# Where tokens, FFN rows and scan rows begin in SBUF: two unused tiles in a two-layer macaron block

**Trace summary.** The page is one execution under the profiler, slowest core; times in us unless marked ns, Lnnn a source line. Parts: engine busy times, 40 slices in busy tenths (PEclk is TensorE's granted clock), DMA queues, the critical chain, the costliest instruction groups (busy, mean ns, idle before and its releaser), DMA issues.

```text
span 193.6 us, 4360 instructions; the slowest of 8 cores (193.1 to 193.6 us)
## 1 busy us (share of the span) xinstructions
PE 188.0 (97%) x1542; PEld 177.2 (92%) x1542; DVE 147.3 (76%) x460; ACT 95.2 (49%) x265; POOL 77.8 (40%) x94
## 2 busy tenths in 40 slices
PE   7999999999999999999999999999999989999993
PEld 5889998999898999999999999999988777999992
DVE  1388777889698768958879867889878966667853
ACT  3265644640640343552467747657475421667550
POOL 5110594001031066947755854146441511254620
PEclk9999999999999999999999999999999999999999
DMA  5999633000000014442000000000000000000000
GB/s 113 191 317 314 237 108 112 2 0 0 3 2 3 0 36 132 107 110 59 0 0 3 0 0 3 2 2 3 0 0 3 0 0 5 0 0 2 3 0 27
DMA packets 5383, 9.20 MB, mean 48 GB/s; under 512 B 754, under 2 KB 2162, under 8 KB 5362
## 3 DMA queue, kind: packets, MB, share of 16 engines
q1 hardware_dynamic: 5074, 8.83, 16.1%
q10 hardware_dynamic: 288, 0.10, 0.2%
HBM read 8.80 MB, written 0.13 MB: 46 GB/s over the span
## 4 chain that ended last, share of the span: by engine, by line
PE 94%; DVE 2%; issue 1%; POOL 1%; ACT 0%; DVEq 0%; POOLq 0%
PE bank L411 89%; PE bank L1333 3%; PE bank L559 1%; PE bank L626 0%; DVE x_own L1366 0%; POOL rstd L460 0%; ACT gw L1077 0%; DVE x_own L1348 0%; PE bank L751 0%; PE bank L554 0%; PE bank L548 0%; DVE fired L1087 0%; DVE stats L501 0%; PE bank L769 0%; DVE x_own L1107 0%
## 5 line engine op out<-in xcount | busy, mean ns | idle before, releaser
L411 PE MATMUL bank<-xT_hi,w_hi 128*128 128x256 f32 x162 | 49.0, 302 | 0.0
L1265 ACT ACTIVATE hid<-bank,cols 128x256 f32<-128x256 f32 x96 | 38.6, 475 | 18.5 <-PE bank L411 18.3
L411 PE MATMUL bank<-xT_lo,w_hi 128*128 128x256 f32 x162 | 45.6, 281 | 0.0
L411 PE MATMUL bank<-xT_hi,w_lo 128*128 128x256 f32 x162 | 45.5, 281 | 0.0
L1284 POOL TENSOR_TENSOR h_lo<-hid,h_hi 128x512 fp32r<-128x512 f32 x21 | 30.8, 1467 | 35.5 <-DVE h_hi L1274 35.5
L411 PEld LDWEIGHTS bank<-xT_hi,w_hi 128*128 128x128 f32 x162 | 30.6, 189 | 0.2 <-issue 0.2
L411 PEld LDWEIGHTS bank<-xT_hi,w_lo 128*128 128x128 f32 x162 | 30.7, 190 | 0.0
L411 PEld LDWEIGHTS bank<-xT_lo,w_hi 128*128 128x128 f32 x162 | 30.5, 188 | 0.0
L411 PE MATMUL bank<-idle_rows 128*128 128x256 bf16 x209 | 28.6, 289 | 1.2 <-POOL idle_rows L1585 1.1
L1159 ACT ACTIVATE s_buf<-bank 128x256 f32<-128x256 f32 x44 | 16.9, 384 | 25.9 <-PE bank L411 25.6
L1274 DVE CAST h_hi<-hid 128x512 fp32r<-128x512 f32 x44 | 22.9, 528 | 7.7 <-PE bank L411 4.3
(11 more groups left out here) (184 smaller groups left out, 331.7 us busy)
## 6 DMA issues: line engine op xcount, KB each, us to landing
raw<-in_w SPq DMA_DIRECT2D x16, 256.0 KB, 3.0
rows<-in_rows SPq DMA_DIRECT2D x1, 836.5 KB, 10.1
gw<-in_w SPq DMA_DIRECT2D x1, 512.0 KB, 8.1
w_down<-in_w SPq DMA_DIRECT2D x1, 448.0 KB, 9.9
gw<-in_w SPq DMA_DIRECT2D x1, 384.0 KB, 7.6
gw<-in_wt SPq DMA_DIRECT2D x1, 320.0 KB, 9.1
x<-in_x SPq DMA_DIRECT2D x2, 128.0 KB, 3.2
gw<-in_w SPq DMA_DIRECT2D x2, 128.0 KB, 4.5
```

Of the source, the lines that this page charges most:

```text
L411: return nc.tensor.matmul(dst, lhsT, rhs, start=start, stop=stop)
L1265: nc.scalar.activation(half_of(hid[:, G % HIDS, :], k), half_of(UP[G % 2], k), ACT.Silu, bias=cols[:, t:t + 1]).then_inc(m_silu, 1)
```

**Timings so far.**

| | before |
|---|---|
| time, median of 3 runs | 196.03 us (195.79 to 196.05) |
| the profiled execution's own time | 195.42 us |
| its span, slowest core | 193.6 us (193.1 to 193.6 over 8 cores) |
| TensorE busy | 188.0 us, 97%, 1542 matmuls |
| VectorE (DVE) busy | 147.3 us, 76% |
| ScalarE (ACT) busy | 95.2 us, 49% |
| GpSimd (POOL) busy | 77.8 us, 40% |
| granted TensorE clock | 0.998 to 1.0 on all cores |
| DMA | 9.20 MB, mostly in the first 20 us and from 65 to 95 us |

**Computes.**

```python
x = x + 0.5 * _L0_ffn_ref(_layernorm(x))    # 8 experts, top 2, hidden 176: silu(x w_g) * (x w_u), w_d
x = x + _L0_attn_ref(_layernorm(x), ...)    # gated linear attention: a scan over 512 tokens
x = x + 0.5 * _L0_ffn_ref(_layernorm(x))
x = x + 0.5 * _L1_ffn_ref(_layernorm(x))    # 8 experts, top 2, hidden 512: silu(x w1 + b1) w2 + b2
x = x + _L1_attn_ref(_layernorm(x), ...)    # spiking attention, 16 heads of 8
x = x + 0.5 * _L1_ffn_ref(_layernorm(x))
```

```python
h = jax.nn.silu(jnp.einsum('td,edh->eth', flat_x, w1) + b1[:, None, :])
y = jnp.einsum('eth,ehd->etd', h, w2) + b2[:, None, :]
flat_out = jnp.einsum('etd,te->td', y, comb)
```

**Patch.** Two tiles that nothing reads or writes are declared: one of 72 f32 per partition (288 bytes) ahead of `x`, and one of 64 f32 per partition (256 bytes) ahead of `s_buf`. So the tiles from `x` to `gT` move up by 288 bytes in each partition, and those from `s_buf` on by 544 bytes. Every instruction, wait and order stays.

```diff
         neg_half, warm_in, warm_out = small[:, 0:3 * T], small[:, 3 * T:3 * T + 1], small[:, 3 * T + 1:3 * T + 2]
 
 
+        sb("to_line_of_x", [P, 72])
         x = sb("x", [P, TT, P])
         idle_rows = sb("idle_rows", [P, W], BF16)
         x_own = sb("x_own", [P, T, P])
...
         RING = 3
+        sb("to_line_of_hidden", [P, 64])
         s_buf = sb("s_buf", [P, 2, W])
         hid = sb("hid", [P, HIDS, 2 * W])
         h_hi = sb("h_hi", [P, RING, 2 * W], F32R)
```

**Predicted.** TensorE was taken to bound the kernel, with 94% of the chain of waits. The terms summed to 0 to -0.3 us in the likeliest case; the forecast was 195.8 us, 8 in 10 between 191.5 and 196.5.

**Outcome.** New time over old: 0.995, so faster.

The changed kernel takes 195.14 us (median of 10 executions, 194.51 to 196.06) against 196.06 us before (195.79 to 196.43, 10 executions). The ratio is 0.995, with a 95% interval from 0.9932 to 0.9968: faster by half a per cent, clear of the noise.

What follows compares the result with a forecast made beforehand.

Steps and rivals of the forecast that it cites:

- TensorE bounds the kernel: Whole kernel: 94% of the chain of waits is TensorE's work; DVE, ACT and POOL appear only in two short tails.
- DVE and the other engines don't care: Vector side: no visible price of the 32-byte offset; a gain could only be a few ns at a row's start.
- The 0.1 to 0.2 us that the sum allowed for DVE: Some 40 DVE instructions on the chain, a few ns each: a gain of at most 0.1 to 0.2 us.
- The f32 products show the price of a shifted row: About 250 full f32 TensorE products: 3 ns each, 0.7 us at most, most of it overlapped.
- the likeliest sum: Whole kernel: a change of 0 to -0.3 us in the likeliest case.
- The 275 and 278 ns that the step compared: f32 products: 275 ns with moving rows ahead of the shifted tiles (w0_down), 278 ns from one behind them (raw).
- Up to 12 ns a product is overhead: Some 750 products of 256 columns: start every 0.12 us against 107 ns; the excess may be weight exchange or alignment.
- one line in sixteen read twice: Same 750 products: 6.7 ns each, 5.0 us back, time 191.0 us; chance one in five.
- The assumption about the addresses: Tiles from the tokens on: rounding small tiles up to 32 bytes, they begin 32 bytes past a multiple of 64 before.
- The strongest way to slower: New addresses let TensorE reads collide with other engines' writes: 1 ns on each of 750 products, 196.8 us; slower 0.13.

Runs made afterwards that it cites:

- the one whose xT rows lie 96 bytes off: Changed kernel with four 32-byte pads that put only xT_hi, xT_lo, h_hi and h_lo back to 32 bytes past a multiple of 64; 197.77 us, ratio 1.0102.
- the kernel with the four pads: Kernel before plus four unused 32-byte tiles, so that only xT_hi, xT_lo, h_hi and h_lo begin at multiples of 64; 195.09 us, ratio 0.9942.

**Why the prediction held in its range and missed in its likeliest case.**

**The cause of the outcome.** The kernel became faster because TensorE's fp32r products of 256 columns follow one another faster: every 115.3 ns in the mean and not every 118.2 ns, 750 times. The pace depends on where the moving rows (`xT`, `h`) begin against the weight tiles that are loaded meanwhile, counted here within 128 bytes. With both at the same residue it is 119.4 ns, 32 bytes apart 118.2 ns, 64 bytes apart 115.3 ns, in the mean of one core's neighbouring products. The change raised the distance from 32 to 64 bytes. The proof is a pair of kernels with the moving rows at the very same addresses: with weights at the same residue 196.85 us (1.0047 of the kernel before), with the weights and the small tiles behind them moved by 64 bytes 194.24 us (0.9914). On the same chip as the latter, moving weights and rows together by 64 bytes left 196.74 us.

**TensorE bounds the kernel, so nothing but its pace and two tails can change: right.** Its share of the chain is 94% in both kernels.

**DVE and the other engines don't care: right.** DVE's 422 and 687 ns stayed to the nanosecond, and the two kernels that differ by 2.6 us leave all rows that these engines read and write behind `x` at the same addresses. The 0.1 to 0.2 us that the sum allowed for DVE are not there.

**The f32 products show the price of a shifted row, 3 ns at most, so the likeliest sum is 0 to -0.3 us: this step failed.** It took a comparison of one sort of product as a bound for another. Plain f32 products of 128 columns (`w_down`, `hid`) start every 111.5 ns before and every 111.3 ns in the changed kernel, near enough the same (111.3 to 111.7 ns in all eight kernels); fp32r products take 256 columns in almost the same time, and it is only their steps that the placement moved. (That they lack the slack which the f32 products have is a reading of this, not shown by a run.) The 275 and 278 ns that the step compared were also durations of overlapping instructions, which stayed equal where the steps changed. The gain was 0.9 us in the time and 1.6 us in the span of a core at full clock. So the range of 191.5 to 196.5 us held because it had room for 5 us of gain from a mechanism that isn't there, and what the forecast of 195.8 us had of the gain stood on terms that gave next to nothing.

**Up to 12 ns a product is overhead, of weight exchange or of alignment; one line in sixteen read twice would give 5.0 us back: the place was right, the mechanism and the size were not.** Of the 11.5 ns above 106.7 ns the change took 2.9. A line read twice for a start off a multiple of 64 would make every start at a multiple of 64 fast, and one unused tile of 96 bytes ahead of `x`, which puts all moving rows there, made the kernel slower, 196.85 us. The assumption about the addresses (32 bytes past a multiple of 64) was right, as the build shows, but it was half of what had to be counted: the weights' addresses were never looked at.

**The strongest way to slower, 1 ns on each of 750 products and 196.8 us: it didn't happen here, and happened almost to the number in the kernel with the tile of 96 bytes,** at 1.2 ns and 196.85 us. That it comes from TensorE's own two streams and not from other engines' writes is the reading that fits: moving the weights brings it about and takes it away, with the rows left where they are.

**What was given back.** Of 1.6 us in the span of a core at full clock, 0.9 us arrived in the time. In the ten executions of the changed kernel 40 core spans have a mean clock of 0.996 or more, with a median of 191.9 us, and 40 have less, with a median of 192.8 us; in nine of the ten the slowest core was one of the latter. On core 4 of the profiled execution the granted clock falls in the last FFN, after 6 us in which TensorE was busy in all of its 6.00 us. Stretch, busy us and count of PE, PEld, DVE, ACT and POOL, granted clock, DMA:

```profile
167.00:173.00 6.00, 6.00 (x55) 6.00 (x54) 4.82 (x14) 4.34 (x13) 3.54 (x3) 1.00 0.00 0
173.00:180.00 7.00, 7.00 (x57) 7.00 (x56) 5.91 (x16) 4.34 (x12) 4.04 (x3) 0.86 0.01 4
```

Inside the second stretch the granted clock stands at 0.81 from 175 to 179 us, between TensorE's two levels of 1.2 and 2.4 GHz, and the three other cores of that die show 0.81 to 0.84 from 175 to 180 us. The same stretch on core 0, at full clock (2.4 GHz):

```profile
173.00:180.00 7.00, 7.00 (x63) 7.00 (x62) 6.43 (x18) 4.80 (x14) 3.67 (x3) 1.00 0.01 4
```

Six products fewer in 7 us, about 0.7 us, which is what is missing. Before, the profiled execution has no such fall. The kernel with the tile of 96 bytes and its weights moved by 64 bytes has the same pace and kept its clock in 38 of 40 core spans, again with a median of 191.9 us, and so it arrived at 194.24 us. So the fall accounts for the 0.9 us between the two kernels, and the denser stream alone doesn't bring it on; whether it has a part in it, or the chip of that execution was more given to it, no run here tells apart.

**Still open.** In the best placement a third of the steps stay at 117 to 119 ns, in whole runs between two breaks of the stream, and what puts a run into the one pace or the other isn't found. That two reads of SBUF by TensorE, of moving rows and of weights, meet in some structure of that width was inferred from residues and not seen, and the width isn't settled. h rows 32 bytes off the weights within 128 step at 118.2 ns in the kernel before and at 117.1 ns in the one whose xT rows lie 96 bytes off; by the addresses of the build the distances are 160 and 32 bytes within 256, so that a width of 256 bytes would tell them apart. It fits the other rows as well (every distance of 64 here is one of 192 within 256), while a shift by 256 bytes left 118.4 ns and so speaks against a greater width. Another number stays unexplained by either: h rows at the weights' residue step at 118.5 ns in the kernel with the four pads, whose xT rows lie 64 bytes off, and at 119.6 ns in the two kernels where both sorts of rows lie at it. And the run that moved the weights moved the constants and small tiles ahead of `x` with them; none moves the weights by themselves.

**What to carry to other kernels.**

Where fp32r products fill TensorE, look at the steps between their starts (or at pieces of the chain with a known count), not at their durations, and count the addresses of both operands: moving rows 64 bytes off the weights (counted within 128 bytes) gave 194.24 and 195.14 us here, against 196.06 us for 32 bytes off and 196.85 us for the same residue, at no cost but unused tiles. An alignment rule for one tile alone, "begin at a multiple of 64", would have been the wrong lesson from this change; a second kernel that obeys the rule and loses is what shows it. And read spans of all cores with their clocks before judging a small gain by the time of the slowest.

**What the runs showed of the hardware that was not expected.**

- TensorE's pace in a stream of fp32r products depends on the distance of its two operands: 119.4, 118.2 and 115.3 ns in the mean for 0, 32 and 64 bytes modulo 128. In bf16, the filler products of 256 columns step at 109 ns (median) in every kernel; both of their operands lie in the same tile of zeros, so their distance never changed. For 256 columns the Trainium skill ("TensorE: Matmul & The Clock Gate", "Back-to-back issue gap") gives 262 cycles, which at 2.4 GHz is 109 ns: the bf16 fillers agree, the fp32r products of this case, at 113 to 123 ns, don't.
- The Trainium skill ("SBUF — State Buffer", "Who interferes with whom") names the port pair shared by VectorE and GpSimd as the only contention among the engines and TensorE's two read ports as independent. That the pair contends is seen here in the 3.52 us instruction; against the independence of the read ports stands the pair of kernels that have the moving rows at the same addresses and the weights 64 bytes apart, 10.82 and 10.52 us for the same 92 products. The measurement decides.
- In the best placement the pace comes in modes that hold to the next break of the stream, over dozens of products at times: 113 or 114 ns each, at times after up to five slower steps, or 117 to 119 ns.
- One VectorE instruction, which starts while GpSimd works, ended 0.08 to 0.09 us after the end of a GpSimd instruction on all 64 cores traced; where it missed its turn it took 3.5 to 3.6 us in place of 0.7 us.
